# Graph attention loop: chunks of four slots in rounds of six, summed by a tree of additions, lists loaded by ScalarE

## The chip, the cores and the metric

The kernel runs on one core of one Trainium2 chip. The metric is the device time of one execution in microseconds (us). The kernel before was timed three times: 5451.24, 5460.64 and 5469.41 us, median 5460.64 us.

## The reference

The program is two graph networks one after the other on a graph of 3125 nodes and 103125 directed edges (self loops among them, sorted by destination), with 64 features for each node in float32.

```python
h = relu(layernorm(x)); x = x + L0_gnn(h, edges, edge_weight)      # three GIN layers
h = relu(layernorm(x)); x = x + L1_gnn(h, edges, node_vec)         # three attention (GAT) layers
# one attention layer, 8 heads of c = 32, 32 and 16 channels:
xw = (x @ W).reshape(n, 8, c); al_s = sum(xw*a_src); al_d = sum(xw*a_dst)
logits = leaky_relu(al_s[src] + al_d[dst], 0.2)
e = exp(logits - segment_max(logits, dst)[dst]); alpha = e / segment_sum(e, dst)[dst]
out = segment_sum(alpha[:, :, None] * xw[src], dst) + bias
x = silu(batchnorm(out + x @ adj_w + adj_b))
```

The second network adds one more self loop to every node. The change lies in the attention layers alone: in how the rows `xw[src]` are fetched and summed for each destination.

## The kernel before, in words

**Before the attention.** Edges are sorted, nodes ranked by their number of incoming edges, and the nodes, in that order, laid out in T = 26 tiles of 128: a node is one partition of one tile. The GIN layers run as matmuls against dense adjacency blocks. While they run, `list_tile` writes to `ell_d` in DRAM, for every tile, a list of chunks. A chunk is SLOTS = 8 columns of source numbers (one for each partition; a node with fewer edges gets the number of a padding row) and one column with the tile's number. A tile has as many chunks as its node with the most edges needs. Nodes of similar degree share a tile, so little is padded. For the inputs given the largest degrees of the 26 tiles are 58, 43, 41, 40, 38, 38, 37, 36, 36, 35, 34, 34, 33, 32, 32, 31, 31, 30, 29, 28, 28, 27, 26, 24, 21 and 0. `meta` holds the number of rounds, a round being RING chunks, rounded up.

**One attention layer.** First the node rows are made by matmuls and scattered to a DRAM table `gat_tab` (`store_rows`, L615), each row 8 heads of c channels and one score: 264 floats in the first two layers, 136 in the third. Each node's own row goes to `acc`, its destination score to `sd` and its running maximum to `m_all`. Then comes the loop over rounds, which four engines walk together, each with its own instruction stream, tied by semaphores:

- SyncE (L476 to L483) loads the list of each chunk into `ell` when VectorE has given the list buffer free (`ell_free`).
- GpSimd (`chunk_gathers`, L604) waits for the list, tells VectorE that the tile's number can be read (`tile_known`), waits for a free row buffer (`rows_free`), and issues one indirect DMA for each slot: 128 table rows into `rows_all`. That is 8 gathers a chunk.
- VectorE (L1532) waits for the rows. `weigh` (L1534) computes the scores, the leaky ReLU, the new maximum of each head (slots and the old maximum reduced together) and the exponents' arguments `ex_in`. It reads the next chunk's tile number into a register (`chunk_tile`, L1463), waits for ScalarE, and `fold` (L1548) multiplies the tile's old sum by the shrink factor into a ninth slot (L1551), multiplies the eight rows by their exponentials (L1553) and reduces nine slots to one with a strided `tensor_reduce` (L1554) into `acc`.
- ScalarE (L781) computes the exponentials, once to PSUM and once into the score column of the rows, so that the same sum gives the denominator. The first of the two also frees the row buffer that `rows_free` counts.

There are RING = 3 row buffers, one list for each. `rows_free` starts at RING - LAG = 2, so GpSimd may be two chunks, 16 gathers, ahead of the chunk that was last weighed. Within VectorE all is in one order: weigh 0, fold 0, weigh 1, fold 1, weigh 2, fold 2. `link` makes VectorE wait for its own instruction before the next.

After the loop, `stage_means` divides by the denominators, TensorE turns the means, batch normalisation and SiLU follow, and the next layer begins. The three loops are called the first, second and third loop below.

## Time and profile before

The profile is of another single execution, which took 5458.61 us, with a span of 5456.6 us from first to last instruction.

| | us |
|---|---|
| median of three runs | 5460.64 |
| profiled execution | 5458.61 |
| its span | 5456.6 |
| everything before the first gather of the first loop | about 1134 |
| first loop, first gather to its last sum | 1134 to 2488 |
| second loop | 2586 to 3934 |
| third loop | 4044 to 5379 |
| the rest, between and behind the loops | about 285 |

Busy time of an engine is time in which it executes instructions that touch data. Waits, register instructions and branches don't count, and an indirect DMA on GpSimd counts as busy while GpSimd makes its descriptors, not while the data moves.

### The profile page before, as it was taken

What the parts mean: (1) busy time and instruction counts of PE and PEld (TensorE: products, weight loads), DVE (VectorE), ACT (ScalarE), POOL (GpSimd) and SP (SyncE); (2) the same over time, 40 slices, a digit from 0 to 9 for tenths busy, and PEclk for the clock granted to TensorE, in tenths of its full rate; (3) what the DMA queues carried; (4) which work ended last, traced back from release to release, by engine and by line L of the source; (5) the groups of instructions that cost most, each with busy time, mean ns of one, the idle gap of its engine ahead of it and who ended that gap; (6) DMA issues with size and microseconds to landing.
All of it is one profiled execution on the core that took longest, in us unless ns stands there. A gap on an engine that the chain in (4) does not pass through costs nothing. (4 is left out here: it accounts for less than half of the span.)

```text
span 5456.6 us, 37845 instructions
## 1 busy us (share of the span) xinstructions
PE 809.3 (15%) x8458; PEld 602.9 (11%) x8458; DVE 3179.0 (58%) x4466; ACT 648.4 (12%) x1443; POOL 2926.5 (54%) x3086
## 2 busy tenths in 40 slices
PE   1666765220000000005000000000040000000002
PEld 0555543110000000003000000000030000000001
DVE  5888512446777777773677676777624434444443
ACT  2222400120000000003100000000030000000001
POOL 2000021366666666662666666666546667666664
PEclk9767877555555555557555555555565555555555
DMA  2222564044334433441443344334413222232231
GB/s 62 107 98 92 238 208 182 20 90 95 98 95 94 95 94 98 95 95 39 97 94 94 94 93 100 94 94 95 76 33 48 51 47 52 48 51 51 48 52 22
DMA packets 207385, 467.15 MB, mean 86 GB/s; under 512 B 120396, under 2 KB 122258, under 8 KB 202493
## 3 DMA queue, kind: packets, MB, share of 16 engines
q0 software_dynamic: 129072, 334.37, 28.2%
q1 hardware_dynamic: 65790, 128.60, 6.7%
q10 hardware_dynamic: 12384, 2.25, 0.2%
q8 instruction: 97, 1.59, 0.1%
q14 instruction: 42, 0.34, 0.0%
HBM read 408.30 MB, written 57.10 MB: 85 GB/s over the span
## 5 line engine op out<-in xcount | busy, mean ns | idle before, releaser
L492 POOL DMA_INDIRECT rows_all<-gat_tab,ell_list x2808 | 2661.7, 948 | 1337.6 <-issue 1003.3
L1554 DVE TENSOR_REDUCE acc<-rows_all 128x2376 f32 (+1 forms) x351 | 1296.1, 3693 | 12.1
L1553 DVE TENSOR_TENSOR rows_all<-rows_all,banks 128x2048 f32<-128x2048 f32 (+1 forms) x351 | 675.6, 1925 | 0.0
L996 PE MATMUL banks<-ident,x_st 128*128 128x128 f32 x260 | 55.4, 297 | 4039.5 <-PEq L120 4039.5
L1551 DVE TENSOR_TENSOR rows_all<-acc,banks 128x264 f32<-128x264 f32 (+1 forms) x351 | 135.2, 385 | 844.3 <-issue 664.1
L996 PEld LDWEIGHTS banks<-ident,x_st 128*128 128x128 f32 x260 | 42.5, 205 | 4043.7 <-issue 4043.7
L1539 DVE COPY lrel<-m_all 128x8 f32 x351 | 64.5, 184 | 663.9 <-issue 438.7
L784 ACT ACTIVATE banks<-ex_in 128x72 f32<-128x72 f32 x351 | 82.1, 234 | 2275.4 <-issue 1708.2
L784 ACT ACT_TABLE_LOAD x117 | 150.1, 1283 | 1401.4 <-issue 1289.8
L492 POOL DMA_INDIRECT edges<-sw_d,edge_pick x28 | 32.4, 1156 | 412.0 <-POOLq L120 400.0
L854 PE MATMUL banks<-rows_all 128*128 128x52 bf16 x4992 | 190.1, 203 | 150.6 <-PEq L120 145.7
L496 POOL DMA_INDIRECT gat_tab<-row_st,row_node x78 | 78.0, 1000 | 227.1 <-POOLq L120 120.3
L854 PEld LDWEIGHTS banks<-rows_all 128*128 128x128 bf16 x4992 | 179.3, 108 | 175.6 <-issue 174.2
L1256 DVE TENSOR_TENSOR rows_all<-rows_all,w_two 128x832 bf16<-128x832 bf16 x312 | 165.2, 584 | 0.0
L492 POOL DMA_INDIRECT pair<-sw_d,pick_i x27 | 31.5, 1165 | 185.2 <-POOLq L120 179.1
L1253 DVE TENSOR_TENSOR rows_all<-lane,hi_two 128x2048 bf16<-128x2048 bf16 x104 | 126.7, 1218 | 0.0
L863 PE MATMUL banks<-x_t,h_in 128*64 128x256 f32 x676 | 110.3, 457 | 0.0
L1540 DVE TENSOR_TENSOR score<-rows_all,sd 128x64 f32<-128x64 f32 x351 | 93.1, 265 | 28.5 <-issue 28.5
L1542 DVE TENSOR_REDUCE m_all<-lrel 128x72 f32 x351 | 98.2, 280 | 12.1
L496 POOL DMA_INDIRECT rec_d<-rec,rank_i x26 | 25.3, 973 | 148.4 <-POOLq L120 140.8
L863 PE MATMUL banks<-y_t,h_in 128*64 128x256 f32 x676 | 104.6, 437 | 0.0
L785 ACT ACTIVATE rows_all<-ex_in 128x64 f32<-128x64 f32 x351 | 104.4, 297 | 0.0
(267 smaller groups left out, 1930.5 us busy)
## 6 DMA issues: line engine op xcount, KB each, us to landing
rows_all<-gat_tab,ell_list POOLq DMA_INDIRECT x2808
x_t<-adj_d SPq DMA_DIRECT2D x11, 3328.0 KB
y_t<-adj_d SPq DMA_DIRECT2D x11, 3328.0 KB
adj_d<-x_t SPq DMA_DIRECT2D x7, 3328.0 KB, 10.3
adj_d<-y_t SPq DMA_DIRECT2D x6, 3328.0 KB, 10.2
ell_list<-ell_d SPq DMA_DIRECT2D x351, 4.5 KB
acc<-key_d SPq DMA_DIRECT2D x1, 1664.0 KB, 6.1
acc<-vec_d SPq DMA_DIRECT2D x1, 1664.0 KB, 22.5
```

The costliest lines, as they stand in the source:

```text
L492: return g.indirect_dma_start(out=dst, out_offset=None, in_=table, in_offset=bass.IndirectOffsetOnAxis(ap=idx, axis=0))
L496: return g.indirect_dma_start(out=table, out_offset=bass.IndirectOffsetOnAxis(ap=idx, axis=0), in_=data, in_offset=None)
L784: s.activation(exp_ps[u], ex_in[:, :, :], ACT.Exp).then_inc(rows_free, 1)
L785: s.activation(rows[u][:, 0:SLOTS * width].rearrange("p (r h q) -> p r h q", h=HEADS, q=c + 1)[:, :, :, c], ex_in[:, 0:SLOTS, :], ACT.Exp) ...
L854: last = t.matmul(part_ps[n][:, q, :], hi_hot[n][:, q, :], lo_w[n][k][:, q, :], start=(k == 0), stop=(k == WEIGHT_PARTS - 1))
L863: last = t.matmul(agg_ps[bank][low:low + D, :], h[:, r, :], adj[u][:, r * WIDE:(r + 1) * WIDE], start=(r == 1), stop=(r >= T - 2), tile_po ...
L1253: v.tensor_tensor(pairs(hi_hot[n]), lanes(P), each(hi_two[u], P), ALU.is_equal)
L1256: last = v.tensor_tensor(pairs(lo_w[n][k]), pairs(lo_hot[n]), each(w_two[u][k], PAIR * T), ALU.mult)
L1542: link(v.tensor_reduce(plane(m_all[:, now, :]), lrel[:, :, :].rearrange("p r h -> p h r"), AX.X, ALU.max))
L1551: v.tensor_tensor(kept[u], at, shrink[u].unsqueeze(2).to_broadcast([P, HEADS, c + 1]), ALU.mult)
L1553: link(v.tensor_tensor(msg, msg, exp_ps[u][:, 0:SLOTS, :].unsqueeze(3).to_broadcast([P, SLOTS, HEADS, c]), ALU.mult))
L1554: link(v.tensor_reduce(tile_of(sums, tile), by_slot[u], AX.X, ALU.add))
```

## The change

All constants and streams of the loop change together:

- SLOTS 8 to 4, RING 3 to 6, LAG 1 to 2, LISTED (chunks in one list load) 1 to 3. A round is 24 slots as before, and GpSimd may be RING - LAG = 4 chunks, 16 gathers, ahead as before.
- With SLOTS 4 the degrees above need 219 chunks, 37 rounds of six: 888 gathers a layer. With SLOTS 8 they need 116 chunks, 39 rounds of three: 936.
- `fold` multiplies the old sum in place, and sums the slots by a tree of additions in place of the reduction.
- VectorE weighs the next chunk ahead of folding this one, within a round, and reads the tile numbers two ahead, without the check of the register's bounds.
- ScalarE loads the lists, two loads a round, and activates Exp once ahead of the loop. The first round's chunks are copied behind the last, so that the loads of the last round fetch the next layer's first lists.
- `sd` and `m_all` move into `acc`, behind each tile's sums.

```diff
-SLOTS = 8
+SLOTS = 4
-RING = 3
+RING = 6
-LISTED = 1
+LISTED = 3
-LAG = 1
+LAG = 2
...
-            take(sp, ell_done)
-            rounds = sp.value_load(meta[0:1, 0:1], min_val=1, max_val=CHUNKS // RING)
-            for layer in range(3):
-                with sp.Fori(0, rounds) as it:
-                    for n in range(LISTS):
-                        take(sp, ell_free)
-                        sp.dma_start(ell_list[n][:, :], ell_d[:, bass.ds(it * RING + n * LISTED, LISTED), :].rearrange("p k c -> p (k c)"))\
-                          .then_inc(ell_landed[n], 16)
...
+            take(act, ell_done)
+            rounds = act.value_load(meta[0:1, 0:1], min_val=1, max_val=CHUNKS // RING)
+            for n in range(LISTS):
+                load_list(n, 0)
+            act.dma_start(ell_d[:, bass.ds(rounds * RING, RING), :], ell_d[:, 0:RING, :]).then_inc(ell_wrapped, 16)
...
+                s.activation(shrink[RING - 1], zero_t[:, 0:HEADS], ACT.Exp)
+                act.wait_ge(ell_wrapped, 16)
                 with act.Fori(0, rounds) as it:
                     for u in range(RING):
                         take(act, exp_in)
                         s.activation(exp_ps[u], ex_in[:, :, :], ACT.Exp).then_inc(rows_free, 1)
                         s.activation(rows[u][:, 0:SLOTS * width].rearrange("p (r h q) -> p r h q", h=HEADS, q=c + 1)[:, :, :, c],
                                      ex_in[:, 0:SLOTS, :], ACT.Exp).then_inc(exp_done, 1)
+                        if u % LISTED == LISTED - 1:
+                            load_list(u // LISTED, (it + 1) * RING)
...
             def chunk_tile(u):
-                return dve.value_load(ell[u][0:1, TILE_AT:TILE_AT + 1], min_val=0, max_val=T - 1)
+                return nc.values_load(ell[u][0:1, TILE_AT:TILE_AT + 1], engines=(mybir.EngineType.DVE,), min_val=0, max_val=T - 1,
+                                      skip_runtime_bounds_check_because="list_tile writes the numbers of T tiles and no others")
...
-                        if u % LISTED == LISTED - 1:
-                            signal(ell_free)
...
-                        at = sums[:, bass.ds(tile, 1), :].rearrange("p a (h q) -> p (a h) q", h=HEADS)
-                        v.tensor_tensor(kept[u], at, shrink[u].unsqueeze(2).to_broadcast([P, HEADS, c + 1]), ALU.mult)
+                        at = sums_h[:, bass.ds(tile, 1), :, :].rearrange("p a h q -> p (a h) q")
+                        dve.wait_ge(exp_done, u + 1)
+                        v.tensor_tensor(at, at, shrink[u].unsqueeze(2).to_broadcast([P, HEADS, c + 1]), ALU.mult)
                         msg = row_h[u][:, :, :, 0:c]
                         link(v.tensor_tensor(msg, msg, exp_ps[u][:, 0:SLOTS, :].unsqueeze(3).to_broadcast([P, SLOTS, HEADS, c]), ALU.mult))
-                        link(v.tensor_reduce(tile_of(sums, tile), by_slot[u], AX.X, ALU.add))
-
-                    tiles = [known_tile(0)]
+                        half = SLOTS // 2
+                        while half:
+                            low, high = rows[u][:, 0:half * width], rows[u][:, half * width:2 * half * width]
+                            link(v.tensor_tensor(low, low, high, ALU.add))
+                            half //= 2
+                        at = tile_of(sums, tile)
+                        link(v.tensor_tensor(at, at, rows[u][:, 0:width], ALU.add))
+
+                    known = [known_tile(0), known_tile(1)]
+                    weigh(0, known[0])
                     for u in range(RING):
-                        weigh(u, tiles[u])
                         if u + 1 < RING:
-                            tiles.append(known_tile(u + 1))
-                        take(dve, exp_done)
-                        fold(u, tiles[u])
+                            dve.wait_ge(exp_done, u + 1)
+                            weigh(u + 1, known[u + 1])
+                        fold(u, known[u])
+                        if u + 2 < RING:
+                            known.append(known_tile(u + 2))
                     link.reset()
+                    signal(exp_done, -RING)
```

## Rows read from the trace of the kernel before

**Rows 1.** The page, part 1: busy us, share of the span, instructions.

```profile
PE 809.3 (15%) x8458; PEld 602.9 (11%) x8458; DVE 3179.0 (58%) x4466; ACT 648.4 (12%) x1443; POOL 2926.5 (54%) x3086
```

**Rows 2.** Groups of instructions in the first loop: count, busy, mean ns, idle before.

```profile
L492 POOL DMA_INDIRECT rows_all<-gat_tab,ell_list x936 | 888.0, 949 | 446.6 <-issue 338.0 <-POOLq L120 105.8 <-ACT banks L784 2.6
L1554 DVE TENSOR_REDUCE acc<-rows_all 128x2376 f32 x117 | 511.9, 4375 | 4.1
L1553 DVE TENSOR_TENSOR rows_all<-rows_all,banks 128x2048 f32<-128x2048 f32 x117 | 266.8, 2280 | 0.0
...
L784 ACT ACT_TABLE_LOAD x39 | 50.0, 1283 | 450.7 <-issue 389.9 <-ACTq L120 60.7
```

**Rows 3.** The same view of the second loop.

```profile
L492 POOL DMA_INDIRECT rows_all<-gat_tab,ell_list x936 | 887.9, 949 | 452.9 <-issue 318.0 <-POOLq L120 129.3 <-ACT banks L784 5.6
```

**Rows 4.** The same view of the third loop.

```profile
L492 POOL DMA_INDIRECT rows_all<-gat_tab,ell_list x936 | 885.8, 946 | 438.0 <-issue 347.3 <-POOLq L120 52.3 <-ACT banks L784 38.4
L1554 DVE TENSOR_REDUCE acc<-rows_all 128x1224 f32 x117 | 272.3, 2328 | 4.0
L1553 DVE TENSOR_TENSOR rows_all<-rows_all,banks 128x1024 f32<-128x1024 f32 x117 | 142.0, 1214 | 0.0
...
L1551 DVE TENSOR_TENSOR rows_all<-acc,banks 128x136 f32<-128x136 f32 x117 | 34.7, 296 | 374.9 <-issue 328.5 <-DVEq L120 40.2 <-ACT rows_all L785 6.2
```

**Rows 5.** Timeline of VectorE, first loop: start, duration, instruction, idle before.

```profile
2054.67 0.20 DVE L1539 COPY lrel<-m_all 128x8 f32 x1 [0.27 <-issue]
...
2055.65 0.23 DVE L1543 TENSOR_TENSOR ex_in<-lrel,m_all 128x72 f32<-128x72 f32 x1
2056.72 0.43 DVE L1551 TENSOR_TENSOR rows_all<-acc,banks 128x264 f32<-128x264 f32 x1 [0.83 <-issue]
...
2059.38 4.40 DVE L1554 TENSOR_REDUCE acc<-rows_all 128x2376 f32 x1
2064.04 0.17 DVE L1539 COPY lrel<-m_all 128x8 f32 x1 [0.27 <-DVE acc L1554]
```

**Rows 6.** Timeline of VectorE where one round ends and the next begins.

```profile
2037.92 4.37 DVE L1554 TENSOR_REDUCE acc<-rows_all 128x2376 f32 x1
2044.01 0.17 DVE L1539 COPY lrel<-m_all 128x8 f32 x1 [1.72 <-issue]
```

**Rows 7.** Timeline in the third loop, two weighings in a slow stretch.

```profile
4111.95 0.23 DVE L1543 TENSOR_TENSOR ex_in<-lrel,m_all 128x72 f32<-128x72 f32 x1
...
4129.27 0.17 DVE L1539 COPY lrel<-m_all 128x8 f32 x1 [9.48 <-issue]
...
4131.54 0.23 DVE L1543 TENSOR_TENSOR ex_in<-lrel,m_all 128x72 f32<-128x72 f32 x1
...
4134.19 0.95 POOL L492 DMA_INDIRECT rows_all<-gat_tab,ell_list  x1 [9.40 <-ACT banks L784]
```

**Rows 8.** The tile number's read on VectorE's sequencer: duration ns min/median/max.

```profile
L1464 DVEq TENSOR_LOAD <-ell_list x351: 1/307/1402, 1133.4 to 5361.8; - x176
L1464 DVEq FUSED_REGOPS  x351: 1/190/1397, 1133.8 to 5362.1; - x176
```

**Rows 9.** SyncE's list loads: duration ns min/median/max.

```profile
L482 SPq DMA_DIRECT2D ell_list<-ell_d x351: 4/702/1423, 1029.6 to 5339.9; - x176
```

**Rows 10.** Timeline of VectorE behind the first loop: two inputs in SBUF.

```profile
2490.85 0.69 DVE L1568 TENSOR_TENSOR x_st<-acc,den 128x512 f32 x1 [0.57 <-DVEq L113]
```

**Rows 11.** ScalarE in the GIN loops: a Relu inside a loop.

```profile
L705 ACT ACTIVATE gin_mid<-banks,b x39: 457/469/477, 171.7 to 981.7; 64x256 f32<-64x256 f32 x26, 128x256 f32<-128x256 f32 x13
```

**Rows 12.** Timeline in the GIN stage: a gather that starts beside an instruction with two SBUF inputs.

```profile
147.76 1.22 DVE L1253 TENSOR_TENSOR rows_all<-lane,hi_two 128x2048 bf16<-128x2048 bf16 x1
...
148.41 1.39 POOL L492 DMA_INDIRECT edges<-sw_d,edge_pick  x1 [0.30 <-issue]
```

35 lines of the change are left out of this document (17 added, 18 removed).

## The prediction

> **What bounds the kernel now.** I read the page's busy shares first, then the groups of instructions of each of the three attention loops, then timelines inside them. The shares alone name no bound: VectorE is busy 58% of the span, GpSimd 54% [rows 1]. The groups by loop say more. In each loop GpSimd issues 936 gathers, and its busy time and the idle time before them sum to 888.0 + 446.6 = 1334.6 us, 887.9 + 452.9 = 1340.8 us and 885.8 + 438.0 = 1323.8 us [rows 2 to 4], 3999.2 us of the 5458.6. That is 1.426, 1.433 and 1.414 us a gather. The third loop has rows half as wide and VectorE's two large instructions there take half as long (1.214 and 2.328 us for 2.280 and 4.375) [rows 2, 4], yet the price of a gather moves by 1%. So VectorE's arithmetic does not set the time of the third loop, nor do bytes.
>
> A gather in a row of gathers costs 0.95 us and the usual gap of 0.30 [rows 12], 1.25 us; 936 of them would be 1172 us. Some 160 us a loop are pauses in which GpSimd has no free row buffer. The timeline shows where they come from. There are two kinds of stretch. In a quick one VectorE takes 2064.04 - 2054.67 = 9.37 us for a chunk of 8 slots in the first loop [rows 5], under GpSimd's 8 x 1.25 = 10.0. In a slow one every instruction of VectorE's sequencer (waits, register reads, address sums) is drawn out: in the third loop two weighings in a row are 4131.54 - 4111.95 = 19.6 us apart, with 9.48 us of "issue" before the second, and GpSimd then waits 9.40 us for the exponential that frees its buffer [rows 7]. The read of the tile number has a median of 0.307 us and a maximum of 1.402 us [rows 8]; SyncE's list load is hit too (median 0.702 us, maximum 1.423) [rows 9]. In the timelines these stretches come some 30 us after gathers have begun to follow each other without a pause and end once GpSimd has paused for 5 to 10 us, in all three loops. What causes them no row says. But it reads like a circle: steady gathers, slow VectorE, buffers used up, GpSimd pauses, quick VectorE. That would give about 1.42 us a gather whatever VectorE computes, which is what the three loops show.
>
> **The change part by part.** *Fewer gathers.* Chunks of four waste fewer padding slots: 888 in place of 936 a loop, 48 x 3 = 144 fewer, 5.1%. At GpSimd's own 1.25 us that is 180 us, at the full price of 1.424 us 205 us.
>
> *VectorE, first two loops.* An element costs (2.280 - 1.214) / 1024 = 1.04 ns [rows 2, 4]. Weighing takes 2054.67 to 2055.88, 1.21 us [rows 5]; four of its instructions lose 32 elements, 0.13 us: 1.08. The in-place shrink costs what L1551 does to the start of the next, 2059.38 - 2056.72 - 2.28 = 0.38. The product of 4 x 256 elements is the third loop's L1553, 1.21. For additions with both inputs in SBUF the row is L1568, 0.69 us for 512 elements [rows 10]: 0.71 for the 528 of the first, 0.43 for each 264 of the other two, and 0.03 between. A fold is 0.38 + 1.21 + 0.71 + 0.43 + 0.43 + 0.09 = 3.25, and six chunks are 6 x (1.08 + 3.25) = 26.0 us. To that come the joints. Between weighing and folding nothing is waited for any more: 0.83 us [rows 5] shrinks to what the sequencer needs, between 0.03 and 0.83, I take 0.1 (6 x 0.1 = 0.6). After a fold come 0.27 us as now, and four times a tile number's read, which stands behind the fold's last wait and so beside nothing, 0.307 + 0.190 and gaps, 0.56: 4 x 0.83 = 3.3, and one bare 0.3. The turn of the round costs 1.72 [rows 6] and one more tile number, 2.3, and the first exponential of a round is still waited for in full, 0.8. Sum: 26.0 + 0.6 + 3.3 + 0.3 + 2.3 + 0.8 = 33.3 us for 24 slots in quick stretches. Now it is 3 x 9.37, 1.28 for the table load and 1.72 - 0.27 for the turn, 30.8 us. So the tree does not make VectorE quicker here: it replaces 4.38 us per 8 slots by 2 x 1.66, but the weighing is done twice as often (+0.95), the shrink too, and four tile reads lose their cover. VectorE needs 37 x 33.3 = 1232 us a loop, GpSimd 888 x 1.25 = 1110. VectorE is the bound of the first two loops in quick stretches.
>
> *VectorE, third loop.* Shrink 0.25, product of 512 elements 0.68, additions of 272, 136 and 136 elements 0.44 + 0.30 + 0.30, gaps 0.09: 2.06. With 1.08: 3.14, six of them and 7.3 us of joints 26.1 us, 967 us a loop, under GpSimd's 1110.
>
> *ScalarE.* The Exp ahead of the loop should take the table load out of it: 39 a loop, 1.283 us each [rows 2], of which each stands between a weighing and its fold. That the tool carries the table's state into a loop I read from the GIN loops, where the Relu runs 39 times and no table load stands beside it [rows 11]. Its gain is in the sum above (1.28 a round). If it stays in the loop it costs 37 x 1.28 = 47 us in each of the first two loops. Two list loads a round move to ScalarE, behind the exponentials; VectorE waits for ScalarE's next exponential only after a fold of 3.25 us, and the load took SyncE 0.7 us (bounds 0 and 1.4) [rows 9], so I take nothing. GpSimd may use chunk 6 only once chunk 2's exponential has let its list be loaded; with four chunks of lead that wait is covered, and I take nothing there either (bounds 0 and some 2 us, twice a round). The list pass before the loops writes 80 for 72 words a block, beside the GIN stage: nothing.
>
> *The slow stretches.* This is the open term, for the trace shows no loop in which VectorE is late by itself. Lower end: they vanish, because VectorE now paces GpSimd at 33.3 / 24 = 1.39 us a gather in two loops. Upper end: they cost as much for each instruction as now, below. I take the price that held in all three loops, 1.424 us a gather: 24 slots in 34.2 us, a little over the 33.3 that VectorE needs. The sum is 5458.6 - 3999.2 x 48 / 936 = 5458.6 - 205.1 = 5253.5 us. The median of the runs lies 2.0 us over the profiled execution: 5255 us.
>
> *A gather beside an addition.* One gather of the GIN stage starts 0.57 us before VectorE's L1253 ends, and takes 1.39 us in place of 0.95 [rows 12]. The additions are of the same kind: two inputs in SBUF. With 0.71, 0.43 and 0.43 us of them and four short ones in a chunk of 5.55 us, a gather that starts at a random time waits (0.50 + 0.19 + 0.19 + 0.14) / 2 / 5.55 = 0.09 us. GpSimd would then need 888 x 1.34 = 1190 us in the first two loops, still under VectorE's 1232, so it costs nothing there; in the third, with shorter additions, 0.05 us, 44 us if GpSimd were the bound. The Trainium skill (SBUF — State Buffer, Who interferes with whom) says that a VectorE instruction with two SBUF inputs contends with a GpSimd instruction that reads SBUF, while a reduction never does: a rule against this change. By that rule, the trace agrees, and the sum is the one just given.
>
> **The rivals.** *The stretches vanish.* VectorE's own pace in the first two loops, GpSimd's in the third: 1232 + 1232 + 1110 (1154 with the waits beside additions) = 3574 to 3618 us in place of 3999: 5035 to 5080 us. For it: steady pauses of GpSimd might do what the long ones do now, and SyncE, which is slowed with VectorE, has nothing left to do. Against it: pauses of 2 to 3 us now do not end a stretch.
>
> *Slower: the stretches charge by the instruction, and there are more.* A round of VectorE has 24 instructions on data now and 60 after, and with waits and register instructions, my estimate from the source, about 65 now and 105 after. The stretches now cost 1334.6 / 39 - 30.8 = 3.4 us a round in the first loops and 1323.8 / 39 - 30.0 = 3.9 in the third. At 105 / 65 = 1.6 times: 33.3 + 5.5 = 38.8 and 30.0 + 6.3 = 36.3 us, 37 x (2 x 38.8 + 36.3) = 4214 us, 5674 us in all. It decides where a round averages more than 3999.2 / 111 = 36.0 us. For it: where VectorE is the bound nothing covers its delays, and my forecast leaves 1.8 us a round. Against it: the third loop has slow chunks of 19.6 us and pays no more than the first.
>
> *The table load stays*: 5253.5 + 2 x 47, 5350 us. *The waits beside additions come on top of the price of 1.42*: 888 x (0.09 + 0.09 + 0.05) = 204 us, no change, 5455 us; against it, a longer gather leaves shorter pauses.
>
> **How the numbers follow.** Forecast 0.50 (its own range 5190 to 5340), stretches gone 0.15, slower by stretches 0.20, table load 0.10, waits on top 0.05. What a measurement of this kernel can tell from no change is about 0.3%, 16 us. Faster 0.75, same 0.05, slower 0.20. The range of 5070 to 5540 us leaves out the fastest part of the second case and the half of the slower one.
>
> **What would show it.** In the profile after: 888 gathers a loop at 1.40 to 1.44 us with their idle time; the three additions at 0.71, 0.43, 0.43 us; a quick round of VectorE near 33.3 us; table loads of L784's line gone from the loop; gathers whose mean rises from 0.949 us. The forecast is wrong if a gather's price moves from 1.42 either way, for then the circle is not what sets it: towards 1.25 to 1.39 the stretches went, over 1.50 VectorE's instructions became the bound.

## The result, and the profile after

The changed kernel takes 5393.8 us (median of 6 runs, 5382.66 to 5396.27); the kernel before, on the same chip, 5468.08 us (5451.24 to 5469.41). The ratio is 0.9868, 95% interval 0.9853 to 0.9882: 74 us faster, where the forecast had 205. That lies outside the range of 5190 to 5340 us that the prediction gave to its own case. The profiled execution took 5383.3 us; its span of 5381.8 us is 74.8 under that of before.

The busy shares are again no help; part 1 of the page after answers [rows 1]:

```profile
PE 818.0 (15%) x8458; PEld 606.9 (11%) x8458; DVE 3125.3 (58%) x8318; ACT 593.5 (11%) x1962; POOL 2854.4 (53%) x2942
```

The groups of the first loop after (count; busy us, mean ns; idle before and what ended it), which answer [rows 2]:

```profile
L481 POOL DMA_INDIRECT rows_all<-gat_tab,ell_list x888 | 870.6, 980 | 448.8 <-issue 287.3 <-POOLq L120 153.0 <-ACT banks L784 7.3
L1554 DVE TENSOR_TENSOR rows_all<-rows_all,banks 128x1024 f32<-128x1024 f32 x222 | 269.5, 1214 | 0.0
L1558 DVE TENSOR_TENSOR rows_all<-rows_all 128x528 f32<-128x528 f32 x222 | 157.2, 708 | 67.5 <-remote 41.4 <-issue 10.4 <-DVE rows_all L1554 9.1
L1558 DVE TENSOR_TENSOR rows_all<-rows_all 128x264 f32<-128x264 f32 x222 | 97.7, 440 | 21.3 <-DVE rows_all L1558 12.8 <-issue 1.4
...
L784 ACT ACTIVATE banks<-ex_in 128x40 f32<-128x40 f32 x222 | 46.1, 208 | 1226.7 <-ACTq L120 636.4 <-issue 590.3
```

The same view of the second loop, then of the third [rows 3, 4]:

```profile
L481 POOL DMA_INDIRECT rows_all<-gat_tab,ell_list x888 | 870.3, 980 | 449.3 <-issue 272.8 <-POOLq L120 165.9 <-ACT banks L784 9.0
...
L481 POOL DMA_INDIRECT rows_all<-gat_tab,ell_list x888 | 849.2, 956 | 449.6 <-issue 306.3 <-POOLq L120 138.2 <-ACT banks L784 4.6
L1558 DVE TENSOR_TENSOR rows_all<-rows_all 128x272 f32<-128x272 f32 x222 | 98.2, 443 | 168.6 <-remote 126.5 <-issue 27.6 <-DVE rows_all L1554 8.8
```

Busy and idle of the gathers sum to 1319.4 + 1319.6 + 1298.8 = 3937.8 us, 61.4 less than before; the other 13 us lie between the loops. A gather now costs 1.486, 1.486 and 1.463 us, where it cost 1.426, 1.433 and 1.414. That rise is where the expected gain went. 144 gathers less at 1.25 us are 180 us. The gathers themselves became longer (980, 980 and 956 ns for 949, 949 and 946), which takes 888 x (0.031 + 0.031 + 0.010) = 64 us back. Their idle time beyond the usual 0.30 us between two is (448.8 + 449.3 + 449.6) - 2664 x 0.30 = 548.5 us for 1337.5 - 2808 x 0.30 = 495.1 before: 53 us more, with 5% fewer gathers. 180 - 64 - 53 = 63, near the 61 found.

VectorE's quick stretch is quicker than forecast. Its timeline in the first loop after (start, us, instruction, idle before):

```profile
1210.51 0.43 DVE L1561 TENSOR_TENSOR acc<-acc,rows_all 128x264 f32 x1
1211.58 0.22 DVE L1541 COPY lrel<-acc 128x8 f32 x1 [0.64 <-DVE acc L1561]
...
1212.55 0.43 DVE L1552 TENSOR_TENSOR acc<-acc,banks 128x264 f32 x1
1212.90 1.21 DVE L1554 TENSOR_TENSOR rows_all<-rows_all,banks 128x1024 f32<-128x1024 f32 x1
1214.14 1.18 DVE L1558 TENSOR_TENSOR rows_all<-rows_all 128x528 f32<-128x528 f32 x2
1215.36 0.46 DVE L1561 TENSOR_TENSOR acc<-acc,rows_all 128x264 f32 x1
```

Weighing takes 0.97 us, the fold starts as soon as it ends, and the next chunk starts 0.64 us after the last addition: 4.85 us a chunk, 30.85 us a round at its quickest. But a round takes 36.0 us as a mean, from the first chunk of one to that of the next (35.7 us by the gathers, 1319.4 / 37). The slow stretches look like this now (third loop, [rows 7] of before):

```profile
4123.27 0.19 DVE L1543 SCALAR_TENSOR_TENSOR lrel<-score 128x32 f32<-128x32 f32 x1
4124.62 0.22 DVE L1544 TENSOR_REDUCE acc<-lrel 128x40 f32 x1 [1.16 <-issue]
4125.34 0.20 DVE L1545 TENSOR_TENSOR ex_in<-lrel,acc 128x40 f32<-128x40 f32 x1 [0.49 <-DVE acc L1544]
4125.45 0.29 DVE L1552 TENSOR_TENSOR acc<-acc,banks 128x136 f32 x1
4125.66 0.68 DVE L1554 TENSOR_TENSOR rows_all<-rows_all,banks 128x512 f32<-128x512 f32 x1
4130.22 0.44 DVE L1558 TENSOR_TENSOR rows_all<-rows_all 128x272 f32<-128x272 f32 x1 [3.88 <-remote]
4131.63 0.30 DVE L1558 TENSOR_TENSOR rows_all<-rows_all 128x136 f32<-128x136 f32 x1 [0.96 <-DVE rows_all L1558]
```

The instructions last as long as ever; what is late is the start of each that waits for the one just before it, here by 0.5 to 3.9 us. L1552 and L1554, which wait for nothing on VectorE, start at once. Register instructions are not drawn out any more: the tile number's read after answers [rows 8], with a maximum of 0.32 us for 1.40.

```profile
L1466 DVEq TENSOR_LOAD <-ell_list x666: 98/306/320, 1132.7 to 5295.5; - x167
```

The waits of VectorE after (us in total, times, longest) name the late starts by line. The two rows on top are of the first instruction of a chunk, and hold the turn of the round, the address sums and the wait for rows as well; the others are late starts alone:

```profile
DVE lrel L1541 <- issue: 326.4, 243, 11.9
DVE lrel L1541 <- DVE acc L1561: 233.4, 296, 1.9
DVE rows_all L1558 <- remote: 206.4, 63, 4.6
...
DVE acc L1544 <- DVE lrel L1543: 80.7, 103, 1.2
DVE ex_in L1545 <- DVE acc L1544: 78.1, 99, 1.2
DVE lrel L1543 <- remote: 76.8, 36, 2.6
```

GpSimd has a wait of its own that before did not have. In before, a gather that has waited for a buffer starts 0.79 us behind the end of the exponential that frees it. In the kernel after, 52 of the gathers that begin the first or the fourth chunk of a round start later, 2.7 us behind it as a median, and 1.2 to 1.5 us behind the last packet of their list. One of them, in the first loop:

```profile
1413.09 0.21 ACT L784 ACTIVATE banks<-ex_in 128x40 f32<-128x40 f32 x1 [8.96 <-ACTq L120]
...
1413.28 0.35 ACTq L748 DMA_DIRECT2D ell_list<-ell_d  x1
...
1415.85 1.09 POOL L481 DMA_INDIRECT rows_all<-gat_tab,ell_list  x1 [5.91 <-POOLq L120]
```

The exponential of the third chunk frees the buffer for the seventh (the lead is four chunks), and right behind it ScalarE loads the list that holds the seventh: the gather needs both, and the list lands last. Counted over the trace, the idle time of GpSimd beyond the 0.79 us is 32, 32 and 25 us in the three loops, 89 us in all. With eight slots (e2, e6, e9, e10, e15) it is nothing: there the list is loaded one chunk sooner than it is needed.

### The profile page after: what moved, and what is told of

Read it like the earlier page. It is cut to its first block and busy times, and to the rows that moved or that the text cites. A ratio compares the mean times of both kernels' runs of the same rounds, so it can differ in the third digit from the quotient of the medians.

```text
span 5381.8 us, 41672 instructions
## 1 busy us (share of the span) xinstructions
PE 818.0 (15%) x8458; PEld 606.9 (11%) x8458; DVE 3125.3 (58%) x8318; ACT 593.5 (11%) x1962; POOL 2854.4 (53%) x2942
## 5 line engine op out<-in xcount | busy, mean ns | idle before, releaser
L1558 DVE TENSOR_TENSOR rows_all<-rows_all 128x528 f32<-128x528 f32 (+3 forms) x1332 | 675.6, 507 | 375.2 <-remote 206.4
L1554 DVE TENSOR_TENSOR rows_all<-rows_all,banks 128x1024 f32<-128x1024 f32 (+1 forms) x666 | 690.0, 1036 | 0.0
L784 ACT ACTIVATE banks<-ex_in 128x40 f32<-128x40 f32 x666 | 138.3, 208 | 3659.6 <-ACTq L120 2061.4
L1561 DVE TENSOR_TENSOR acc<-acc,rows_all 128x264 f32 (+1 forms) x666 | 260.5, 391 | 83.3 <-DVE rows_all L1558 49.0
L1552 DVE TENSOR_TENSOR acc<-acc,banks 128x264 f32 (+1 forms) x666 | 254.4, 382 | 27.4 <-DVE acc L1561 14.1
L1543 DVE SCALAR_TENSOR_TENSOR lrel<-score 128x32 f32<-128x32 f32 x666 | 128.2, 193 | 159.2 <-remote 76.8
L1544 DVE TENSOR_REDUCE acc<-lrel 128x40 f32 x666 | 148.7, 223 | 108.4 <-DVE lrel L1543 80.7
L1545 DVE TENSOR_TENSOR ex_in<-lrel,acc 128x40 f32<-128x40 f32 x666 | 134.6, 202 | 112.3 <-DVE acc L1544 78.1
L785 ACT ACTIVATE rows_all<-ex_in 128x32 f32<-128x32 f32 x666 | 161.0, 242 | 0.0
L1542 DVE TENSOR_TENSOR score<-rows_all,acc 128x32 f32<-128x32 f32 x666 | 138.5, 208 | 0.0
```

Of the source, the lines that this page charges most:

```text
L784: s.activation(exp_ps[u], ex_in[:, :, :], ACT.Exp).then_inc(rows_free, 1)
L785: s.activation(rows[u][:, 0:SLOTS * width].rearrange("p (r h q) -> p r h q", h=HEADS, q=c + 1)[:, :, :, c], ex_in[:, 0:SLOTS, :], ACT.Exp) ...
L1542: link(v.tensor_tensor(score[:, :, :], row_h[u][:, :, :, c], sd[:, now, :].to_broadcast([P, SLOTS, HEADS]), ALU.add))
L1544: link(v.tensor_reduce(plane(m_all[:, now, :]), lrel[:, :, :].rearrange("p r h -> p h r"), AX.X, ALU.max))
L1545: v.tensor_tensor(ex_in[:, :, :], lrel[:, :, :], m_all[:, now, :].to_broadcast([P, SLOTS + 1, HEADS]), ALU.subtract)\
L1552: v.tensor_tensor(at, at, shrink[u].unsqueeze(2).to_broadcast([P, HEADS, c + 1]), ALU.mult)
```

## The experiments

I call a wait "at once" when an instruction of VectorE waits for the one issued just before it. The price is busy and idle time of a loop's gathers (with that of the memsets between them in e17 and e18) over their count, in the three loops of the profiled execution; "ratio" is against the kernel before in the same call, with its 95% interval.

| kernel | gathers a loop | price, us a gather | median us | ratio |
|---|---|---|---|---|
| before | 936 | 1.426, 1.433, 1.414 | | 1 |
| after | 888 | 1.486, 1.486, 1.463 | 5393.8 | 0.9868 [0.9853, 0.9882] |
| e1 reduction for the tree | 888 | 1.496, 1.496, 1.450 | 5394.3 | 0.9921 [0.9904, 0.9939] |
| e2 eight slots | 928 | 1.423, 1.433, 1.417 | 5411.0 | 0.9946 [0.9928, 0.9965] |
| e3 half the lead | 888 | 1.469, 1.473, 1.491 | 5375.4 | 0.9885 [0.9866, 0.9903] |
| e4 no list loads | 888 | 1.459, 1.462, 1.454 | 5339.5 | 0.9820 [0.9803, 0.9836] |
| e5 look-ahead over the round's end | 888 | 1.444, 1.438, 1.448 | 5297.7 | 0.9745 [0.9723, 0.9766] |
| e6 eight slots, reduction | 928 | 1.383, 1.386, 1.381 | 5315.2 | 0.9781 [0.9762, 0.9800] |
| e7 before, tree alone | 936 | 1.421, 1.417, 1.440 | 5448.8 | 1.0021 [1.0006, 1.0036] |
| e8 before, four slots alone | 888 | 1.659, 1.666, 1.553 | 5815.7 | 1.0702 [1.0680, 1.0723] |
| e9 e6 with e5's look-ahead | 928 | 1.378, 1.383, 1.377 | 5324.6 | 0.9797 [0.9783, 0.9810] |
| e10 the same with the tree | 928 | 1.407, 1.398, 1.403 | 5362.1 | 0.9862 [0.9847, 0.9877] |
| e11 after, four small copies | 888 | 1.581, 1.572, 1.602 | 5680.3 | 1.0458 [1.0442, 1.0474] |
| e12 after, one long copy | 888 | 1.457, 1.455, 1.478 | 5345.6 | 0.9826 [0.9813, 0.9840] |
| e13 woven, four slots | 888 | 1.450, 1.444, 1.428 | 5279.9 | 0.9708 [0.9695, 0.9720] |
| e14 woven, waits at once | 888 | 1.488, 1.525, 1.490 | 5445.2 | 1.0003 [0.9978, 1.0027] |
| e15 woven, eight slots | 928 | 1.379, 1.379, 1.378 | 5307.8 | 0.9755 [0.9743, 0.9768] |
| e16 no fold | 888 | 1.408, 1.406, 1.402 | 5186.6 | 0.9534 [0.9520, 0.9548] |
| e17 e13 with small pauses | 888 | 1.454, 1.455, 1.454 | 5330.5 | 0.9757 [0.9743, 0.9772] |
| e18 e15 with small pauses | 928 | 1.411, 1.413, 1.407 | 5387.4 | 0.9857 [0.9842, 0.9873] |

**e1.** The edit, on the kernel after (each buffer gets a fifth slot, `kept`, for the old sum):

```diff
-    v.tensor_tensor(at, at, shrink[u]...., ALU.mult)
+    v.tensor_tensor(kept[u], at, shrink[u]...., ALU.mult)
...
-    (the three additions of the tree)
+    link(v.tensor_reduce(tile_of(sums, tile), by_slot[u], AX.X, ALU.add))
```

> The changed kernel with VectorE's reduction over five slots in place of the tree of additions (each buffer gets its fifth slot back); everything else stays. In the first two loops three chained additions of 0.71, 0.43 and 0.43 us go and one reduction comes, by the reduction of before (3.7 us for nine slots as a mean) an estimate of 2.2 us: the quick round of six chunks 30.85 + 6 x 0.6 = 34.5 us. Theory A, the slow stretches charge VectorE by the chained instruction: 8 links a chunk instead of 10, so 4.1 us a round instead of 5.1, in all 38.6 us a round in the first two loops against 36.0, about 5600 us. Theory B, the rise from 1.42 to 1.48 us a gather comes from gathers that wait beside additions of two SBUF inputs: the mean gather goes back from 0.98 to 0.95 us, the small lengthenings (21 us a loop) go, and the stretches stay as they are: 39 us a round, less 0.6, again near 5600. The two differ in the gathers' duration and in the loss over the quick round (4.1 against 4.5 us or more).

Measured: 5394.3 us, 0.5% over the change by the two ratios (the calls ran on different chips, so I compare ratios across calls). The first loop's groups and, in a window inside it (1300 to 2440 us), the waits of VectorE:

```profile
L481 POOL DMA_INDIRECT rows_all<-gat_tab,ell_list x888 | 839.2, 945 | 488.8 <-issue 279.1 <-POOLq L120 205.7 <-DMA ell_list<-ell_d 3.7
...
L1557 DVE TENSOR_REDUCE acc<-rows_all 128x1320 f32 x222 | 552.8, 2490 | 13.5 <-remote 6.0
```

```profile
DVE lrel L1543 <- issue: 70.4, 54, 1.8
DVE lrel L1543 <- DVE acc L1557: 48.9, 76, 0.8
```

VectorE now needs 2.49 us where the tree took 1.6, and its rounds in that window are all alike, 35.8 to 36.1 us. The rows shown are of a chunk's first instruction, the same in every round; no other instruction starts late (in the kernel after the same window has 37.0 us before L1558, 16.5 before L1544 and more). The gathers are back at 945 ns. So in the first two loops 5 us a round more of VectorE's own work cost little more than 5 us a round of lateness. Both theories missed the size (5600 expected); B's part on the gathers' length held.

**e2, e6.** Eight slots (`SLOTS = 8`, `RING = 4`, `LISTED = 2`; 116 chunks, so 928 gathers, not the 960 of the expectation) with all else of the change, and then e1's edit on top.

> The changed kernel with chunks of eight slots in rounds of four (960 gathers a loop instead of 888, the lead of the gathers stays at 16, lists for two chunks at a time). Tree, look-ahead, Exp table and ScalarE's list loads stay. VectorE issues 11 chained instructions for eight slots instead of 20. Theory A (stretches charge by the chained instruction): loss per 24 slots 5.1 x 33/60 = 2.8 us over GpSimd's own 30.0, 1.37 us a gather, 1315 us a loop, as long as with four slots: 5370 to 5420 us. Rival C, the price of a gather follows from the gathers alone and not from VectorE's program: 1.475 us x 960 = 1416 a loop, about 5690 us. Rival B (gathers that wait beside the additions) has as many added elements per slot as before it and so also gives about 1.46.

> The run with eight slots in rounds of four, with the reduction over nine slots in place of the tree. With the tree a loop took 1317 us for 928 gathers, of which the lengthened gathers (1.010 against 0.946 us) are 60 us and the pauses some 90. Theory B, these gathers wait beside additions whose two inputs lie in SBUF: the gathers go back to 0.946 us and 55 to 60 us a loop go with them; VectorE needs 27.9 us for 24 slots, still under GpSimd's 30.0: 1.36 us a gather, about 5240 us. Rival: the reduction's longer chunk takes VectorE's slack, so the pauses grow by what the gathers give back, as in the run with four slots, where nothing was gained: 1.42 us a gather, 5390 to 5420 us.

The group of the gathers in the first loop of e2, then of e6:

```profile
L481 POOL DMA_INDIRECT rows_all<-gat_tab,ell_list x928 | 937.8, 1011 | 382.6 <-issue 306.3 <-POOLq L120 72.2 <-ACT banks L784 4.0
```

```profile
L481 POOL DMA_INDIRECT rows_all<-gat_tab,ell_list x928 | 879.9, 948 | 403.4 <-issue 393.5 <-POOLq L120 7.4 <-ACT banks L784 2.5
```

e2's loops are 3965 us together, some 27 more than the changed kernel's, with 120 gathers more. It has 24 waits at once in 24 gathers where the change has 42, and the price is back at before's; that edit also takes the list's landing out of GpSimd's path. In e6 the 58 us of longer gathers go, and 21 us come back as idle time: a gain of 1.7% over e2, of which theory B had forecast nearly twice as much. The one long reduction is better here than the short additions.

**e3, e4.** `LAG = 4` in place of 2, so a lead of two chunks; and `act.sem_inc(ell_landed[...], 16)` in place of the list load in the loop, which leaves out the right lists.

> The changed kernel with a lead of two chunks (8 gathers) instead of four (16) for GpSimd; nothing else changes. If slow stretches begin only after some 30 gathers without a pause, GpSimd now stops earlier and more often for a short time, the stretches are shorter or do not begin: 1.30 to 1.40 us a gather, 4930 to 5200 us. Rival: the lead only bridges the stretches, and with half of it each stretch stops GpSimd sooner without ending sooner: 1.55 us a gather, about 5580 us. Theory A by itself says 1.48, no change.

> The changed kernel without the list loads inside the loops: ScalarE only counts up the semaphore, so every round gathers the rows of the first round's lists. This leaves out the right lists and their transfers. Rival D, ScalarE's transfers of the lists in the middle of the gathers set off or prolong the slow stretches: the price falls to 1.43 us a gather or less, 5250 us or less. Theory A: they have nothing to do with it, 1.47 to 1.48 us a gather, 5370 to 5400 us.

With half the lead most late starts are gone from the first two loops (the row of L1558 behind a "remote" event fell from 206.4 to 51.2 us in all), but GpSimd pauses once in nearly each round instead, 4.4 us as a mean, before the gather that waits for the round's first Exp. The price is the same within 1 to 2%. Without the list loads the ratio falls by 0.5% and the price by 0.6 to 1.8%, less than rival D asked for. The gathers of its three loops take 3884.5 us, 53 less than the changed kernel's, and the waits for a list, 89 us there, are down to 1 us: six tenths of them reach the gathers' time. Fewer bytes move too, and the rows fetched are those of one round over and over, so the 53 us are not cleanly the lists' alone. That is a part of the loss, and not its main cause; the lead is none.

**e5.** The weighing of the next round's first chunk goes ahead of the last fold:

```diff
+    weigh(0, known_tile(0), 0)
-    with dve.Fori(0, rounds) as it:
+    with dve.Fori(0, rounds - 1) as it:
...
-        if u + 1 < RING:
-            weigh(u + 1, known[u + 1])
+        weigh(u + 1, known[u + 1], it) if u + 1 < RING else weigh(0, known_tile(0), it + 1)
         fold(u, known[u])
...
+    (the last round, without a next)
```

> The changed kernel with the look-ahead carried over the end of the round: the first chunk of the next round is weighed ahead of the fold of the last, as within a round (one weigh ahead of the loop, a loop of one round less, and the last round behind it). Nothing else changes; 888 gathers a loop. Theory F, the loss sits once in each round, where the first Exp of a round comes only behind the last fold and the turn (in the changed kernel the pauses sum to 4.95 us a round and lie at the first and the fifth chunk): they shrink to below 2 us, 1.33 us a gather, about 5000 us. Theory S, slow stretches of VectorE set in after so many gathers without a pause, whatever the round does (in the run with eight slots each began some 60 gathers behind a pause and cost 8 us of pause in 96 gathers): 1.37 to 1.42 us a gather, 5100 to 5230 us, with VectorE slow in stretches. Theory A (they charge by the chained instruction, whose number stays): 1.46 to 1.48, 5340 to 5390 us.

Measured 5297.7 us, 1.2% under the changed kernel by the two ratios. GpSimd's idle time beyond 0.30 us a gather fell from 4.9 to 4.2 us a round, and it moved: in the first two loops the pauses had stood at the first and fifth chunk of a round, and are now spread over it. The waits for a list's landing grew, from 89 to 160 us. So the round's end was a real cost, the first of those I can name, but only a sixth of that idle time; theory F wanted them below 2 us.

**e7, e8.** Two parts of the change alone on the kernel before: the tree, with the old sum scaled in place; and `SLOTS = 4`, `RING = 6` (with `LAG = 1`, so a lead of five chunks).

> The kernel before with the tree of additions alone (eight slots, rounds of three, the Exp table reloaded in each round, no look-ahead, lists by SyncE). VectorE's quick round falls from 30.8 to about 27 us, under GpSimd's 30.0. If VectorE's quick round sets the price: 1.43 falls to 1.30 us a gather, 5080 us. If the price comes from the pauses that each round has anyway and from gathers that wait beside the additions (0.06 us each, as in the run with eight slots): pauses of about 3 us a round stay, 1.25 + 0.06 + 0.12 = 1.43, 5430 to 5460 us, no change.

> The kernel before with chunks of four slots in rounds of six alone (888 gathers a loop; reduction over five slots, a list of its own for each chunk loaded by SyncE, no look-ahead, table reloads stay). If the price of a gather does not depend on VectorE's program: 1.43 x 888 = 1270 us a loop, about 5290 us. If VectorE's time for a chunk decides: 1.85 weigh, 0.8 to 1.3 us wait for the Exp, 3.8 fold and 0.3 the tile give some 7 us a chunk, 42 us a round with its turn and 4 us of pauses on top, 1700 us a loop, 6200 to 6700 us.

The tree alone moves nothing (+0.2%): the loops' gathers lengthen from 949 to 1006 ns in the first loop and their idle time falls from 446.6 to 388.5 us. Four slots alone cost 7%. There VectorE's rounds are all 40.0 us in the first two loops, and nothing is late: that kernel is bound by VectorE. So alone the smaller chunks lose 7%, and the rest of the change (the look-ahead, the early Exp table, ScalarE's loads, the unchecked reads) brings that back and some more (e8 to e1, 1.0702 to 0.9921, both with the reduction). The tree gains another 0.5% there, and on the kernel before nothing.

**e9, e10.**

> Eight slots in rounds of four, the reduction over nine slots, and the look-ahead carried over the round's end: the two steps that won alone, together (928 gathers a loop). In the run with eight slots and the reduction all pauses lay at one place of the round, the gather that waits for the first Exp of a round: 4.1 us in 32 gathers. Theory F, the round's end makes these pauses: they go but for the turn, VectorE needs 27.9 us for 24 slots against GpSimd's 30.0, so 1.28 us a gather, 1190 us a loop, about 5040 us. Theory S, VectorE's slow stretches come with uninterrupted gathers and end only in a pause: 6 to 8 us in each 96 gathers remain, 1.32 to 1.34 us a gather, 5150 to 5210 us. If the two gains do not add at all: 5300 us.

> The same with the tree of additions in place of the reduction, which frees 1.2 us of VectorE a chunk of eight slots in the first two loops and 0.8 in the third. Theory B, a gather whose issue falls beside an addition with two SBUF inputs waits for its end: with GpSimd as the bound the 60 us a loop (25 in the third) by which the gathers lengthen are lost in full: 1.35 us a gather where the other has 1.28 to 1.34, 120 to 150 us slower than its sibling. Rival: the lengthening only takes the place of pauses, as in the runs with four slots: within 40 us of its sibling, or faster.

The two edits that won alone do not add: e9 is no faster than e6 (the price 1.378 for 1.383 us), the "do not add at all" of the expectation; pauses that stood in one place in e6 now stand at each chunk's first gather. Its sibling with the tree is 37 us slower: of the 131 us by which its gathers are longer in the three loops, shorter pauses absorb half, and the rest of the difference is made up outside the gathers' loops, in good part between a loop's last gather and the next loop; three tenths reach the time.

**e11, e12.** Behind the last addition of each fold of the kernel after:

```diff
+    for _ in range(4): link(v.tensor_copy(probe[:, 0:1], probe[:, 0:1]))   # e11
+    link(v.tensor_copy(probe[:, :], probe[:, :]))                          # e12, 860 elements
```

> The changed kernel with four more copies of one element per partition on VectorE behind each chunk's last addition, each waiting for the one before (by the 128x1 copies of before, 144 ns and 30 between two: 0.7 us a chunk, 4.2 us a round). They compute nothing that is used. Theory A, slow stretches charge by the chained instruction: on top of the 4.2 us the pauses grow by 24/60 of 5 us, 2.0 us a round, so 6.2 us a round in all, 230 us a loop, about 6080 us; 200 us more than its sibling with one long copy. Rival, the charge goes by time or by the round: as its sibling, at most 4.2 us a round, 5860 us.

> The changed kernel with one copy of 860 elements per partition in the same place (an estimate of 0.67 us from the copies 128x8 and 128x528 of before; with its gap 0.7 us a chunk, as the four small ones). It computes nothing that is used. If VectorE's quick round is what sets the price: 4.2 us a round x 37 x 3 on top, about 5860 us; theory A adds 0.5 us a round for its one more instruction in ten, 5910 us. If VectorE has slack that the pauses hide: under 5700 us.

The groups of the gathers and copies in the first loop, e11 and then e12:

```profile
L482 POOL DMA_INDIRECT rows_all<-gat_tab,ell_list x888 | 862.3, 971 | 541.9 <-issue 284.0 <-POOLq L120 250.1 <-ACT banks L785 6.0
...
L1566 DVE COPY probe<-probe 128x1 f32<-128x1 f32 x888 | 136.3, 154 | 86.7 <-DVE probe L1566 47.8 <-issue 6.0 <-DVE acc L1564 4.5
```

```profile
L482 POOL DMA_INDIRECT rows_all<-gat_tab,ell_list x888 | 943.7, 1063 | 349.8 <-issue 257.9 <-POOLq L120 82.7 <-ACT banks L785 9.2
...
L1565 DVE COPY probe<-probe 128x860 f32<-128x860 f32 x222 | 135.1, 608 | 8.2 <-DVE acc L1564 0.5
```

The same 136 us of busy time in the first loop; one kernel is 335 us slower than the other. The one with the long copy is even faster than the changed kernel without it (0.9826 for 0.9868), though VectorE does 3.9 us more in each round. In its first two loops, but for their beginning, the rounds are all 34.7 us, 30.85 and six copies, and nothing is late; the gathers last 1.06 us, and the idle time beyond 0.30 us falls from 182 to 83 us in the first loop and stays at 184 in the third. The four small copies cost 0.93 us a chunk in quick stretches (36.5 us a round), and 1.7 us a round stays on top; in the third loop, where 5.6 us of copies should have had room, the round grew by 3.5 us, against 0.3 with the long copy. So work on VectorE up to some 35 us a round is nearly free here, and waits at once are not. A part of the difference is GpSimd's wait for the list: 109 us in e11, 29 in e12.

**e13, e14, e15.** The weighing of the next chunk is woven into the fold of this one, with the wait where the result is needed:

```diff
     scored = mark(score = rows + sd)
+    at = at * shrink
     wait(scored);  leaked = mark(leaky step)
+    weighed = mark(msg = msg * exp)
     wait(leaked);  topped = mark(maximum);  wait(topped);  ex_in = difference
+    wait(weighed); (the additions, each waiting for the last)
```

e13 has 19 waits at once in 24 gathers, e14, the same text with each `mark` waited for on the spot, 42, as many as e5. e15 is woven too, with e9's eight slots and reduction, and has 4.

> The run with four slots and the look-ahead over the round's end (1.441 us a gather), with the weighing of the next chunk woven into the folding of this one: score, scaling of the sums, leaky step, product, maximum, difference, then the additions. The waits stand only ahead of the instruction that needs the result, so of ten waits of a chunk for the instruction just before, four are left (difference, the second and third addition, and the end of the round); the tile number is read behind the product. Theory W, stretches charge the waits for the instruction just before: the pauses fall from 4.1 to below 2 us a round and the quick round of VectorE to about 29 us: 1.33 to 1.36 us a gather, 5010 to 5100 us. Theory R, some regulator holds GpSimd at about 35 us for 24 gathers whatever VectorE does: 5290 us, no change.

> The same instructions in the same woven order, but each is waited for at once, ahead of the next instruction, whatever that is. Theory W: the stretches take back what the late waits gave, 1.42 to 1.46 us a gather, about 5260 to 5340 us. Rival: the order alone (the tile number behind the product, the Exp's wait covered) makes the gain, within 30 us of its sibling.

> Eight slots in rounds of four with the reduction and the look-ahead over the round's end (1.377 us a gather, 5325 us), woven in the same way: one wait in eight slots for the instruction just before is left, and one at the end of the round. Theory W: VectorE needs 27 to 28 us for 24 slots in and out of stretches, GpSimd becomes the bound at 1.25 to 1.29 us a gather, 1165 to 1200 us a loop, 4970 to 5070 us. Theory R: 1.375, 5320 us.

e13 is the fastest complete kernel, 2.9% under before and 1.6% under the change by the ratios. e14, the same instructions in the same order, is 165 us slower (its runs are widely spread, and the quickest, 5409 us, is still 120 us above e13's slowest). That pair and e11 with e12 show what the stretches charge: the wait at once, not the instruction. But the number of such waits isn't the whole of it: e14 is 2.6% slower than e5 with as many, VectorE's quickest rounds in the first two loops are 32.2 us for 30.4, and 222 us of its pauses are waits for a list, against 107 in e13 and 160 in e5. But theory W's size was wrong by far: late starts did not vanish in e13, they moved to the waits that were left; and e15 came to 5307.8 us, where theory W had 4970 to 5070 and theory R, a rate that VectorE does not change, 5320. VectorE's waits in e13 between 1133 and 5290 us:

```profile
DVE ex_in L1570 <- remote: 217.5, 103, 2.6
DVE rows_all L1577 <- remote: 175.7, 74, 3.6
DVE lrel L1560 <- remote: 149.0, 95, 2.4
```

**e16.** e5 without the fold: the sums are not computed.

```diff
     def fold(u, tile):
         dve.wait_ge(exp_done, u + 1)
-        (scaling, product, additions)
```

> The run with four slots and the look-ahead over the round's end, with all of the folding left out (scaling, product, additions; only the weighing and the two Exps stay, five chained instructions a chunk instead of ten). The sums are not computed. VectorE needs some 15 us of 30 in a round. If stretches slow VectorE alone: GpSimd never waits for a buffer, 1.25 to 1.27 us a gather, 1115 us a loop, about 4800 us. Theory R (the gathers themselves are held back): 1.38 or more, over 5100 us.

This run narrows it most. The page's part 1 and the gathers of the first loop:

```profile
PE 813.9 (16%) x8458; PEld 604.0 (12%) x8458; DVE 1364.8 (26%) x4988; ACT 593.1 (11%) x1962; POOL 2780.7 (54%) x2942
```

```profile
L481 POOL DMA_INDIRECT rows_all<-gat_tab,ell_list x888 | 839.7, 946 | 410.2 <-issue 373.7 <-POOLq L120 35.9 <-ACT banks L784 0.5
```

VectorE is busy 26% of the span, and its quickest round is 19.5 us, where GpSimd needs 30. GpSimd still pauses 410.2 - 888 x 0.30 = 144 us in the first loop, and a gather costs 1.40 us. Waits for a list are 60 us of the three loops' pauses. The stretches are as deep as it takes: mostly 64 to 72 gathers without a pause, then 10 to 16 us of pauses in two to six pieces, while VectorE's register instructions are drawn out again:

```profile
L1466 DVEq TENSOR_LOAD <-ell_list x666: 1/314/1396, 1133.3 to 5089.2; - x167
```

**e17, e18.** `chain(g.memset(pace[:, :], 0.0))` on GpSimd ahead of every second gather, in e13 and in e15.

> The woven kernel with four slots, and on GpSimd one memset of one element per partition, waited for, ahead of every second gather (by the memsets of before, 0.1 us and as much between, an estimate of 0.2 to 0.3 us: 1.35 to 1.40 us a gather without any pause). Theory R2, the gathers have a rate that they can hold, about 1.376 us each, and what is issued faster is given back in a pause with VectorE slowed until then: the pauses over 1.6 us fall from 4.4 to 0.5 to 1.5 us a round, VectorE's late starts become rare, the sum is 1.38 to 1.42 us a gather, 5170 to 5270 us, at or a little under its sibling. Rival, each pause is set off by an unbroken run of gathers and ended by a pause of its own length: spread pauses come on top, 1.50 us a gather, 5430 us, or, if they prevent the run, 1.35, 5080 us.

> The same memsets in the woven kernel with eight slots and the reduction, whose gathers do not lengthen and whose pauses sum to 3.95 us in 32 gathers (1.377 us a gather). Theory R2: the spread pauses (16 of 0.2 to 0.3 us, 3.2 to 4.8 us a round) take the place of the long ones almost one for one; 1.38 to 1.41 us a gather, 5310 to 5400 us, VectorE's late starts gone. Rival: they come on top, 1.50 us a gather, 5650 us.

Waits in e18: first VectorE's longest row between 1133 and 5290 us, then two of GpSimd's.

```profile
DVE lrel L1559 <- DMA rows_all<-gat_tab,ell_list: 1593.2, 329, 15.5
```

```profile
POOL rows_all L482 <- POOL pace L605: 316.5, 681, 1.8
...
POOL rows_all L482 <- remote: 97.6, 46, 2.6
```

The memset is a wait at once, on GpSimd. In e18 the late starts of VectorE are gone: it only waits for rows, 1593 us of them. The lateness is now in GpSimd's own wait for its memset, up to 1.8 us for an instruction of 0.11. GpSimd hardly waits for a buffer any more (4 to 13 pauses over 1.6 us a loop stand at a chunk's first gather, 40 in e15), and a gather costs 1.41 us all the same. A gather behind a memset starts 0.075 us later than one without, so the memsets by themselves add 0.037 us to the price. In e18 it rose by 0.031, in e17 by 0.014; by the ratios, 1.0% and 0.5% of the whole, it is some 0.02 and 0.01. All of that lies between R2's one for one and on top, so the pair does not settle R2. What it shows is that lateness is not VectorE's own, and that this pacing wins nothing: +0.5% and +1.0% on their siblings.

## Why the prediction was wrong

*What bounds the kernel.* It held in the main. GpSimd's gathers with their pauses are the time of the loops, and VectorE's arithmetic is not: e7, e1 and e12 changed it by some -4, +5 and +3.9 us a round and moved the time by +0.2%, +0.5% and -0.4%. The circle (steady gathers, lateness, buffers used up, a pause) is what the profiles of most kernels show, but not of those that VectorE binds by itself (e8, and the first two loops of e1 and e12), and not of e18, where the buffers are not used up and the gathers are held at 1.41 us by GpSimd's own late starts.

*The step that failed* is "I take the price that held in all three loops, 1.424 us a gather". Three loops of one kernel had shown that the price does not hang on VectorE's arithmetic, and I read from it that it hangs on nothing of VectorE's program. All three loops had the same program: eight slots, the same waits, the same round. Across programs the price runs from 1.377 to 1.666 us. e2, with eight slots and all else of the change, is back at 1.42: the rise comes with the chunks of four. For 24 gathers the change has 60 instructions on VectorE, 42 of them waited for at once, where before had 24 and 15; that is the side on which it costs, by e11 against e12 and e13 against e14. With 1.486, 1.486 and 1.463 in place of 1.424 the sum is 3937.8 in place of 3794 us, 144 us more; the rest of the kernel is 13 us shorter, which leaves the miss of 130 in the profiled execution. How much of the 144 each cause has the runs do not split; two parts that the prediction had put at nothing, the list loads and the gathers beside additions, stand below. The prediction's own signs had 1.40 to 1.44 us for its case and over 1.50 for VectorE as the bound; what came lies between them.

*Fewer gathers.* 888 as forecast; at GpSimd's own 1.25 us they were worth 180 us, as worked out.

*VectorE, quick round.* 30.85 us, forecast 33.3; in the third loop 23.6 for 26.1. The durations were right (additions 0.708 and 0.440 us, third loop 0.443 and 0.303, product 1.214), and so was the wait for a round's first exponential, 0.79 for 0.8. Too high were the weighing (0.97 for 1.08) and most joints: the one behind a fold 0.64 to 0.79 for 0.83, the one inside a chunk zero for 0.1, the turn about 1.8 for 2.3. It mattered little: e12's rounds of 34.7 us made the kernel no slower.

*The table load* left the loop, as forecast: L784's group has no ACT_TABLE_LOAD [rows 2].

*ScalarE's list loads* failed as a second, smaller step. The prediction says that with four chunks of lead GpSimd's wait for a list is covered, and takes nothing. It is not covered: the buffer of chunk 6 is freed by chunk 2's exponential, the list of chunk 6 is loaded behind the same exponential, and no lead is left whenever GpSimd has to wait for that buffer. The waits for a list are 89 us of GpSimd's idle time, 0.8 us a round and so within the bounds given, and e4, which has none, is 53 us shorter in the gathers and 0.5% in the whole.

*A gather beside an addition.* Forecast 0.09 us as a mean and 0.05 in the third loop, measured 0.031 and 0.010. In the timeline of the first loop after it looks like this:

```profile
1407.16 0.71 DVE L1558 TENSOR_TENSOR rows_all<-rows_all 128x528 f32<-128x528 f32 x1 [2.54 <-remote]
1407.24 1.45 POOL L481 DMA_INDIRECT rows_all<-gat_tab,ell_list  x1 [0.30 <-issue]
```

The gather lasts 0.50 us longer than its 0.95, with 0.63 us of the addition left at its start. The mechanism was right and the size too high; the forecast let gathers start at random times. I had said that this costs nothing in the first two loops because VectorE is the bound there. It cost 55 us of gathers in them; how much of that reaches the time was not measured here, but for eight slots e10 beside e9 has three tenths. In e12 a copy of 860 elements, with a single input, lengthens them to 1.06 us as a mean. The Trainium skill (SBUF — State Buffer, Who interferes with whom) names both, instructions with two SBUF inputs against a GpSimd instruction that reads SBUF and copies in their two-port modes against GpSimd, and says that on this chip a reduction never contends. The traces agree: 980 ns beside the additions, 1063 beside the additions and the copy, and 945 beside the reductions of e1.

*The slower rival.* Its mechanism was the nearest: lateness charges by the instruction. With 5.1 us of lateness a round in the first two loops (36.0 - 30.85) it comes close to its 5.5, and the mean round of all three loops, 3937.8 / 111 = 35.5 us, lies just under the 36.0 at which I had put its turn. It counted instructions, where e13 and e14 differ in waits alone, and added it to a quick round that was 2.4 us too long, so its 5674 us missed as well. *The stretches vanish*: a quicker VectorE does not make them vanish (e16); where lateness was gone, VectorE's own round was 34.7 us or more (e1 and e12, first two loops), or GpSimd paused 4.4 us at one place of every round (e3), and the price was 1.46 to 1.50.

*What stays open.* No run got below 1.377 us a gather in any loop, and e16, with VectorE nearly idle, stayed at 1.40. In e9 and e15, whose programs differ much, the mean of 1.378 hides two parts: the first 160 gathers of a loop follow each other at 1.26 to 1.30 us, and from the seventh round on each round of 32 gathers takes 44.80 us, 1.400 us a gather, to within 0.01 us and in all three loops, whatever the length of the rows. That looks like a rate at which gathers can be kept up, with GpSimd issuing faster for a while and something giving the difference back as lateness. A fixed limit of 1.400 it is not: e10 has stretches of 384 gathers at 1.38 to 1.39. It is not the transfers either: in before, after, e15 and e16 the last packet of a gather ends 1.2 to 1.5 us behind the end of its issue as a median of a loop, and within 6.2 us for 99 of 100. Which part of the chip it is, the runs don't say.

Why four slots never came as low as eight has one candidate, which is arithmetic and not a run: without their waits for a list e16 would be at 1.38 (60 us in 2664 gathers), e5 at 1.38 (160 us) and e13 at 1.40 (107 us), but the changed kernel still at 1.44, and e4 shows that not all of such a wait comes back. A kernel with four slots that loads each list one chunk sooner was not run. Nor is the price in proportion to the waits at once: e13 has 19 of them for e5's 42 and won 0.4%, and e15 with 4 is where e9 is with 15.

## What to carry to other kernels

A price measured in three loops of one program is one measurement, not three: before it is carried over a change, ask what all its places had in common (here the number of waits a gather). Where an engine's instructions start late only while another streams indirect DMAs, taking arithmetic from it won nothing here; what won was to put each wait where the result is needed, to use one long instruction for several short chained ones, and to carry the look-ahead over the end of the round. And a lead counts only as far as everything that a step waits for is set off that far ahead: here the buffer was, and the list was not.

## What the runs showed of the hardware

While GpSimd issued 128-row gathers in a row, instructions of VectorE that waited for the one just before started 0.5 to 4.6 us late, and in other programs its register reads took up to 1.4 us for 0.31; in e18 the same lateness stood on GpSimd's own waits, up to 1.8 us, and VectorE had none. I had not expected that it can move from one engine to another. A gather needed 0.945 us and 0.30 to the next, and yet no loop of 888 to 936 of them ran faster than 1.377 us each, with rows of 1056 or of half as many bytes, and in e9 and e15 their pace settled at 1.400 us.
